# Cross attention with a mixture of experts: the softmax scale in the query projection, and the maximum stored negated

## The edit

The query projection's two evictions multiply by the scale and add a bias that was multiplied by it, so the scores come out scaled. The exponential loses its factor, and the maximum is written negated by the reduction; the separate multiplication, its tile and its semaphore go. One small multiplication of the bias is added ahead of the weight split.

```diff
             dve.wait_ge(s_in_w, 64)
+            nc.vector.tensor_scalar(bq_scaled[:], bqk[:, 0:1], SCALE, 0.0, ALU.mult, ALU.add).then_inc(s_bq, 1)
             nc.vector.tensor_copy(wqkv_hi[:], wqkv[:]).then_inc(s_wsplit, 1)
...
-                nc.scalar.activation(q_full[:, q % 2], ps[:, 6 + q % 2], ACT.Identity, bias=bqk[:, 0:1])
+                act.wait_ge(s_bq, 1)
+                nc.scalar.activation(q_full[:, q % 2], ps[:, 6 + q % 2], ACT.Identity, bias=bq_scaled[:], scale=SCALE)
                 nc.scalar.activation(q_hi[:, q * QUAD:(q + 1) * QUAD], ps[:, 6 + q % 2].rearrange("p (b s) -> p b s", s=S),
-                                     ACT.Identity, bias=bqk[:, 0:1]).then_inc(s_qf, 1)
+                                     ACT.Identity, bias=bq_scaled[:], scale=SCALE).then_inc(s_qf, 1)
...
-                                                ACT.Exp, bias=shift[:, half, i:i + 1], scale=SCALE)
+                                                ACT.Exp, bias=shift[:, half, i:i + 1])
...
                 dve.wait_ge(s_score, u + 1)
-                nc.vector.tensor_reduce(top[:, half].rearrange("p (g j) -> p g j", j=J), score, AX_X, ALU.max).then_inc(s_top, 1)
-                dve.wait_ge(s_top, u + 1)
-                nc.vector.tensor_scalar(shift[:, half], top[:, half], -SCALE, 0.0, ALU.mult, ALU.add).then_inc(s_shift, 1)
+                nc.vector.tensor_reduce(shift[:, half].rearrange("p (g j) -> p g j", j=J), score, AX_X, ALU.max,
+                                        negate=True).then_inc(s_shift, 1)
```

More of the change, by code:

```diff
@@ L100, in xattn_moe @@
         v_rest = sb("v_rest", [KEYS, D])
-        top = sb("top", [P, 2, HH])
+        bq_scaled = sb("bq_scaled", [P, 1])
         shift = sb("shift", [P, 2, HH])
@@ L154, in xattn_moe @@
         s_ident, s_pool, s_mask, s_wsplit, s_fsplit = sem("s_ident"), sem("s_pool"), sem("s_mask"), sem("s_wsplit"), sem("s_fsplit")
+        s_bq = sem("s_bq")
         s_whi, s_unread, s_xb, s_nought = sem("s_whi"), sem("s_unread"), sem("s_xb"), sem("s_nought")
@@ L163, in xattn_moe @@
         s_q_slot, s_k_slot, s_v_slot = sem("s_q_slot"), sem("s_k_slot"), sem("s_v_slot")
-        s_score, s_top, s_shift, s_exp = sem("s_score"), sem("s_top"), sem("s_shift"), sem("s_exp")
+        s_score, s_shift, s_exp = sem("s_score"), sem("s_shift"), sem("s_exp")
         s_ptp, s_pth, s_pt, s_osum = sem("s_ptp"), sem("s_pth"), sem("s_pt"), sem("s_osum")
```

## The program it belongs to

```python
# attention, on the layer-normalised x and the context
qp = _split(q @ wq.T + bq, h)
kp = _split(k @ wk.T + bk, h)
vp = _split(v @ wv.T + bv, h)
scale = 1.0 / jnp.sqrt(jnp.asarray(dh, qp.dtype))
score = jnp.einsum('bhqd,bhkd->bhqk', qp, kp) * scale
attn = jax.nn.softmax(score, axis=-1)
val = jnp.einsum('bhqk,bhkd->bhqd', attn, vp)
...
x = x + _L0_xattn_ref(_layernorm(x, axis=-1), ctx_1024, ctx_1024, ...)
x = x + _L0_ffn_ref(_layernorm(x, axis=-1), ...)
```

## Where the time went without the edit

| what | value |
|---|---|
| median time of 3 runs | 568.02 us (565.21 to 568.19) |
| time of the profiled execution | 567.49 us |
| its span | 565.4 us |
| busy: PE / DVE / ACT / POOL | 516.2 / 421.9 / 402.5 / 77.4 us |
| chain that ended last | PE 78%, DVE 7%, POOL 5%, issue 3%, ACT 2% |
| L394 exponentials | 256 of 336 ns mean |
| L584 maximum | 32 of 796 ns mean, 25.5 us busy |
| L586 scaling of the maximum | 32 of 904 ns mean, 28.9 us busy |
| granted TensorE clock, 60 to 80 us, 80 to 100 us | 0.50, 0.50 |
| granted TensorE clock, 158 to 162 us, 200 to 220 us | 0.92, 1.00 |

### Its profile

How to read it: one execution, slowest core, us unless ns; L and a number is a source line. 1 busy time by engine, 2 the same in 40 slices (tenths; PEclk the granted TensorE clock), 3 DMA queues, 4 the chain that set the end, 5 groups by cost and what they waited for, 6 DMA issues and landing times.

```text
span 565.4 us, 8518 instructions
## 1 busy us (share of the span) xinstructions
PE 516.2 (91%) x2800; PEld 422.1 (75%) x2800; DVE 421.9 (75%) x695; ACT 402.5 (71%) x640; POOL 77.4 (14%) x149
## 2 busy tenths in 40 slices
PE   4528988889888999999999999999999999999994
PEld 4317777778777787888778788778878877878883
DVE  5776889888888668768777686876877768685674
ACT  3628878877855867767776776776777677677771
POOL 4782444444211000000000000000000000000000
PEclk9755555555586999999999999999999999999998
DMA  8100000000000400300300210030030020003101
GB/s 242 53 0 2 1 0 0 1 0 0 0 2 0 151 0 3 148 1 1 151 0 0 103 46 0 1 148 0 0 150 0 0 112 38 1 1 150 37 1 37
DMA packets 8219, 22.38 MB, mean 40 GB/s; under 512 B 1211, under 2 KB 6024, under 8 KB 7176
## 3 DMA queue, kind: packets, MB, share of 16 engines
q1 hardware_dynamic: 8200, 22.13, 10.9%
HBM read 20.95 MB, written 1.18 MB: 39 GB/s over the span
## 4 chain that ended last, share of the span: by engine, by line
PE 78%; DVE 7%; POOL 5%; issue 3%; ACT 2%; DMA 2%; SPq 2%; POOLq 1%; DVEq 0%; ACTq 0%
PE ps L815 21%; PE ps L817 21%; PE ps L816 21%; PE ps L881 7%; PE ps L870 4%; POOL curs_r L276 2%; PE ps L971 2%; DMA w12s<-in_w 2%; PE ps L893 1%; DVE shift L586 1%; DVE xn L523 1%; POOL v_rest L286 1%; DVE stats L512 1%; POOL v_slot L288 1%; POOL v_slot L284 1%
## 5 line engine op out<-in xcount | busy, mean ns | idle before, releaser
L464 ACT ACTIVATE hid_or<-ps,b1s 128x1024 f32<-128x1024 f32 x128 | 143.1, 1118 | 94.7 <-PE ps L817 94.7
L718 DVE TENSOR_TENSOR shared_r<-hid_or,shared_r 128x1024 fp32r<-128x1024 f32 x128 | 156.2, 1222 | 71.9 <-ACT shared_r L467 71.1
L467 ACT ACTIVATE shared_r<-hid_or 128x1024 fp32r<-128x1024 f32 x128 | 135.8, 1061 | 4.1
L815 PE MATMUL ps<-shared_r,w_hi 128*128 128x512 f32 x256 | 103.3, 403 | 1.2 <-DVE shared_r L718 0.7
L815 PE MATMUL ps<-curs_r,w_hi 128*128 128x512 f32 x256 | 102.6, 401 | 0.0
L816 PE MATMUL ps<-curs_r,w_lo 128*128 128x512 f32 x256 | 102.2, 399 | 0.0
L817 PE MATMUL ps<-curs_r,w_hi 128*128 128x512 f32 x256 | 102.1, 399 | 0.0
L816 PE MATMUL ps<-shared_r,w_lo 128*128 128x512 f32 x256 | 101.5, 396 | 0.0
L817 PE MATMUL ps<-shared_r,w_hi 128*128 128x512 f32 x256 | 101.5, 396 | 0.0
L727 DVE SCALAR_TENSOR_TENSOR x_or_y<-ps,b2s,shared 128x512 f32<-128x512 f32 x64 | 45.1, 746 | 31.6 <-PE ps L817 30.7
L394 ACT ACTIVATE shared<-ps,shift 128x77 f32<-128x77 f32 x256 | 57.9, 336 | 9.4 <-DVE shift L586 9.4
(11 more groups left out here) (116 smaller groups left out, 479.5 us busy)
## 6 DMA issues: line engine op xcount, KB each, us to landing
shared<-cw_dram SPq DMA_DIRECT2D x8, 2048.0 KB, 7.1
x_or_y<-in_x SPq DMA_DIRECT2D x4, 256.0 KB, 5.7
w12s<-in_w SPq DMA_DIRECT2D x1, 1024.0 KB, 6.1
out<-xb SPq DMA_DIRECT2D x4, 256.0 KB, 2.5
ctx_all<-in_ctx_t SPq DMA_DIRECT2D x1, 616.0 KB
wqkv<-in_w_qkv SPq DMA_DIRECT2D x1, 192.0 KB
cw_dram<-cw_t SPq DMA_DIRECT2D x8, 16.0 KB, 1.4
wo<-in_w_o SPq DMA_DIRECT2D x1, 64.0 KB, 5.1
```

The source lines that it names most:

```text
L464: nc.scalar.activation(hid[:, c % 2], ps_h[:, c % 2], ACT.Gelu_apprx_tanh, bias=b1s[:, c:c + 1]).then_inc(s_gelu, 1)
L467: nc.scalar.activation(hid_hi[:, c % RING], hid[:, c % 2], ACT.Copy).then_inc(s_hi, 1)
L718: nc.vector.tensor_tensor(hid_lo[:, c % RING], hid[:, c % 2], hid_hi[:, c % RING].bitcast(F32), ALU.subtract).then_inc(s_lo, 1)
L815: nc.tensor.matmul(dst, w_hi, a_lo, start=start, stop=False)
```

## A guess before measuring

In the attention loop TensorE was taken as nearly full at clock 0.50, regularly waiting only for GpSimd's key slots, with VectorE's first call also on the path. 568.0 - 6.25 + 0.1 gave about 561.8 us, range 558.5 to 565.0.

## Measured

Faster: a run takes 1.2% less time than it did.

| | before | after |
|---|---|---|
| median time | 566.86 us (4 runs, 565.21 to 568.19) | 560.05 us (4 runs, 559.74 to 560.96) |
| span of the profiled execution | 565.4 us | 557.9 us |
| VectorE busy | 421.9 us | 395.6 us |
| scaling of the maximum | 28.9 us in 32 calls | none |

The ratio is 0.9884, 95% interval 0.9849 to 0.9919: the kernel became faster by 6.8 us in the medians, by 4.6 to 8.6 us within the interval. One of the 19 times of the kernel before on the second chip of the experiments, 591.8 us, was taken at a mean granted clock of 0.767, where the other 18 have 0.866 to 0.873, and is kept apart.

What follows compares the result with a forecast made beforehand.

Steps and rivals of the forecast that it cites:

- What the first call costs: Start of the attention loop: the first multiplication of the maximum stands 6.25 us behind GpSimd; removing it moves the loop up.
- The call stands because its operands are in SBUF while GpSimd runs: Attention loop: the multiplication, SBUF only, lasts 2.10 us beside GpSimd, 0.17 us otherwise; the PSUM-reading maximum keeps 0.8 us.
- It stands until GpSimd pauses: Attention loop: the multiplication ends when GpSimd's key slot ends, 88.62 beside 88.59 us.
- One call is on the path: Loop start: only the first call, 6.25 us, delays exponentials and scores, as no other half is under way.
- The steady loop gains nothing: Steady attention loop: stalls delay exponentials needed three halves later; TensorE still waits 0.73 us for GpSimd's key slots.
- The reduction, the exponentials and the evictions keep their length: Attention: the negating reduction stays as long, as do evictions and exponentials with another factor; no size given.
- The added scaling of the bias, about 0.1 us: Start-up path: one small multiplication added ahead of the weight split costs about 0.1 us.
- The way to the other side, the granted clock: Tail and first expert: the clock rises no earlier or stays down longer, costing 6 us again: 571 us; slower chance 0.04.

Runs made afterwards that it cites:

- weights moved: GpSimd's low part of the second expert weights moved from ahead of the attention loop to behind it, against the kernel before: 563.14 us, ratio 0.9955.

## Afterwards

### Why the prediction was right, and where it was not

The measured outcome is 560.05 us beside 566.86, ratio 0.9884 (0.9849 to 0.9919). Its main cause is shown: at the start of the attention loop a multiplication of 128x8 numbers in SBUF stood 6.24 us behind GpSimd's work, ScalarE and TensorE had nothing else ready, and the change removes it. With that one multiplication put back, 0.2 us later so that GpSimd had begun first, it stood 6.10 us and the kernel took 567.52 us, ratio 0.9998 (0.9972 to 1.0024) to the kernel before. The changes to evictions and exponentials stayed in that run, so they are not where the gain comes from.

- **What the first call costs (forecast 6.25 us).** Right. From the first to the third half's scores the kernel after takes 4.07 us in place of 10.35, 6.28 us less, and the first matmul of the experts' gate, behind the attention, is nearer to the first scores by the same 6.28 us.
- **The call stands because its operands are in SBUF while GpSimd runs.** Right, and it is the input that decides. With the same 32 multiplications reading PSUM and still writing SBUF each took 0.166 to 0.168 us, two of them inside GpSimd's 4.51 us instruction. The Trainium skill, "SBUF — State Buffer", section "Who interferes with whom", says that VectorE and GpSimd share one pair of SBUF ports as an exclusive lock, that a scaling of one operand between SBUF tiles can take that pair, and that the loser blocks; the 6.24 us beside 0.17 us agree.
- **It stands until GpSimd pauses.** Right for the first call, and not for all. In the loop of the kernel before 7 calls came up within GpSimd's run and stood 2.10 us, to its end. In 5 others the same run of instructions followed without a gap, and the call stood only 0.77 or 0.78 us and was let in between the bias addition and the key slots (timeline of the kernel before):

```profile
94.05 0.44 POOL L290 TENSOR_TENSOR v_slot<-v_rest,v_slot 77x128 bf16<-77x128 f32 x1 [0.19 <-POOL v_slot L288]
94.15 0.77 DVE L586 TENSOR_SCALAR shift<-top 128x8 f32<-128x8 f32 x1
...
94.45 0.45 POOL L295 TENSOR_TENSOR xb<-x_or_y,bo 128x128 f32 x1
...
94.86 1.35 POOL L276 TENSOR_TENSOR curs_r<-shared_r,head_mask 128x308 fp32r<-128x308 f32 x2
```

No run shows why. It did not touch the sum, as these calls are off the path.
- **"One call is on the path."** This step failed. In the trace before only the first call is on the path. But the reason given, that no other half is under way, does not hold: the second half's scores were ready as well, and its call comes next at GpSimd's long run. With all but the first put back the second stood 5.57 us, and the kernel took 565.21 us, ratio 0.9992 (0.9979 to 1.0005), so that removing the first alone gained nothing that the times show; with the first two gone and 30 put back the third stood 2.20 us and cost 0.87 us. The sum came out right because the change removes all of them. Counted from the first scores to the fifth half's, the second call's stall is worth 3.33 us and the first call's 6.28; only one of the two happens in an execution, so they do not add.
- **The steady loop gains nothing.** Right. Its period is 7.63 us before and 7.64 after, and TensorE waits 0.73 us for GpSimd's key slots in both. VectorE lost 26.3 us of busy time (421.9 to 395.6) with no effect there; of the 30 calls put back from the third half on, the last 29 cost 0.05 us up to the gate.
- **The reduction, the exponentials and the evictions keep their length.** Right: 795 ns on the mean beside 796, 334 beside 336, and 0.69 us for a query eviction in both.
- **The added scaling of the bias, about 0.1 us.** Right, by the rows: the instruction takes 0.15 us at the start, the weight split begins 0.07 us behind it, and from the end of VectorE's first wait for its inputs to the first eviction of a projection it is 2.70 us in place of 2.64. In the times it is lost, as the first scores start anywhere between 32.23 and 34.12 us in the eight traces of this study (before, after and six experiments).
- **The way to the other side, the granted clock.** In the kernel after it did not happen as described. The rise at the attention's end came forward with the loop: windows of 4 us, TensorE alone (us, busy us and count, granted clock, DMA share, GB/s), in the kernel before

```profile
152.00:156.00 4.00, 4.00 (x34) 0.50 0.00 0
156.00:160.00 4.00, 3.78 (x51) 0.67 0.01 2
160.00:164.00 4.00, 3.91 (x60) 1.00 0.02 4
...
180.00:184.00 4.00, 4.00 (x17) 0.69 0.00 0
184.00:188.00 4.00, 3.52 (x16) 1.00 0.18 41
```

and in the kernel after

```profile
144.00:148.00 4.00, 4.00 (x33) 0.50 0.01 2
148.00:152.00 4.00, 3.78 (x38) 0.66 0.00 0
152.00:156.00 4.00, 3.58 (x65) 1.00 0.02 4
...
168.00:172.00 4.00, 3.57 (x11) 0.60 0.00 0
172.00:176.00 4.00, 3.46 (x16) 1.00 0.00 0
176.00:180.00 4.00, 2.13 (x5) 0.76 0.02 4
180.00:184.00 4.00, 4.00 (x16) 0.82 0.80 319
```

Of the two levels, 1.2 and 2.4 GHz, TensorE has the lower one through the loop and the upper one 8 us earlier than before. That it can come late is shown by the kernel with all multiplications but the first put back: there, by windows of 1 us, it rose 7.3 us behind the last scores in place of 5.4 (before) and 4.5 (after), and the stretch from there to the gate took 20.69 us in place of 19.81. A small part of the fear came true: after the dip at 168 us the clock rose and fell once more (0.76 and 0.82), where before there was one longer dip, and the stretch from the first to the second of the gate's eight writes to DRAM took 40.71 us in place of 39.46. That is not tied to the change: the eight traces have 39.46 to 39.70 us four times and 40.71 to 41.24 us four times, and the kernel with the first multiplication put back 0.2 us later, whose attention ends as late as before, has 41.24. The six stretches to the eighth write together took 281.04 us after and 282.47 before, within the 281.04 to 282.53 of all eight. So 1.25 us lost and 1.43 won there cancel, by chance as far as the traces show.

The forecast of 561.8 us stands against 560.05. The base differs by 1.2 us: it was 568.02 us when the forecast was made and 566.86 with one more run. By the medians the difference is 6.8 us, of which the traces show 6.28; the other 0.5 is within what start-up and expert rounds differ by from trace to trace.

What stays open is how often the kernel before behaves as in its one trace. Its first call and GpSimd's instruction start in the same hundredth of a microsecond there, and a call put back at 0.02 us ahead of GpSimd took 0.17 us. Where it slips in ahead, or is let in early as some calls of the loop are, the second call would stand in its place, and the kernel would lose 3.33 us and not 6.28 at the loop's start. That would fit the chip on which the kernel before took 565.49 us, the same as the kernel that always leaves the stall to the second call (565.21), while kernels without a long stall won only 2.6 us (all calls reading PSUM, 562.92) and 3.6 us (the first call put back but not standing, 561.87). The traces say the same: against the one trace of the kernel before, the four kernels measured on that chip have the first gate matmul 6.1, 5.7, 4.7 and 2.0 us nearer to the first scores (first call put back and not standing, all calls reading PSUM, weights moved, all but the first put back), and their times are only 3.6, 2.6, 2.4 and 0.3 us shorter. It would also fit the other chip, where the times of the kernel before, the one of 591.8 us apart, lie between 564.62 and 569.99 us and the kernel whose first call comes up 0.15 us behind GpSimd's start took the same (567.52 beside 567.60). It is argued and not shown, since only one execution of the kernel before has a trace. The kernel after did not run beside these kernels, so its own gain there is not measured. Nor is it shown why 30 calls put back gave a ratio of 0.9924 beside the change's 0.9884 when the trace has 0.92 us for them; the two intervals overlap.

### What to carry to other kernels

Look for short VectorE instructions between SBUF tiles whose longest duration is many times their shortest, and lay GpSimd's row beside them: if both end together, the time is a wait, and it is worth removing only where nothing else is under way, as at a pipeline's start. Removing the one call that the chain names is not enough when the next in line meets the same GpSimd run; take out the kind of call, give it an operand in PSUM, or let the reduction write the wanted sign. Moving the GpSimd instruction elsewhere can put the stall on what VectorE does there with SBUF operands; here it was a product that stood 2.07 us.

### What the hardware showed that was not expected

- Hundredths of a microsecond decided whether the first call stood. A call coming up 0.01 or 0.02 us ahead of GpSimd's instruction took 0.17 us; one starting in the same hundredth took 6.24 us, one coming up 0.15 us later 6.10 us. The same kernel part with 0.2 us of filler went from ratio 0.9929 to 0.9998.
- The call can stand through several GpSimd instructions, not one: 6.10 us cover an addition, 4.49 us of weights and two key slots, which follow each other without a gap. Where the Trainium skill, "SBUF — State Buffer", section "Summary: rules for kernel authors", lets the second one block until the first finishes, the measurement decides: of the 16 multiplications of the kernel before that took more than their 0.17 us, those of 6.24, 2.10 and 0.69 us stood to the end of GpSimd's unbroken run, five of 0.77 or 0.78 us were let in behind the second instruction, and only two, of 0.33 and 0.35 us, behind the first. What decides between these is open.
- A product of two SBUF operands on VectorE stands as well (2.07 us in place of 0.29), while a reciprocal of one SBUF operand issued 0.3 us earlier, inside the same GpSimd instruction, took 0.26 us, beside 0.25 us elsewhere. The first half of this agrees with what the same page of the Trainium skill says of instructions with two SBUF inputs.
